# Gating the output weights on GpSimd, scaling the means' products on ScalarE, ordering the first gate and up products by part, and one index load moved ahead

### Which function is being tuned?

```python
mod = (_silu(c) @ wmod).reshape(2, 6, 1, 512)
sa, ca, ga, sb, cb, gb = (mod[:, i] for i in range(6))
ga = (2 * (ga >= 0) - 1) * jnp.maximum(jnp.abs(ga), 0.25)     # gb likewise
h = _layernorm(x) * (1 + ca) + sa                             # x: (2, 2048, 512)
q, k, v = (_heads(h @ w.T + b) for w, b in ((q_w, q_b), (k_w, k_b), (v_w, v_b)))   # 16 heads of 32
qp, kp = elu(q) + 1.0, elu(k) + 1.0
kv = einsum('bhsd,bhse->bhde', kp, v)
z = einsum('bhsd,bhd->bhs', qp, kp.sum(axis=2))[..., None]
attn = einsum('bhsd,bhde->bhse', qp, kv) / (z + 1e-6)
x = x + ga * (merge(attn) @ o_w.T + o_b)
h = _layernorm(x) * (1 + cb) + sb
gate, up = h @ lut[gate_idx].T, h @ lut[up_idx].T             # 1376 inner columns
x = x + gb * ((silu(gate) * up) @ lut[down_idx].T)
```

### What does the change do?

- `ow_gated`: GpSimd multiplies the four chunks of the output weights by `ga_row` after it has added the output bias to the core's own rows, and `mean_out` waits for that. ScalarE then writes `m_sb` from the mean products with a per-row scale; before, VectorE did that with both factors. ScalarE's load of the Silu table comes behind these four operations.
- The four chunks of modulated rows have four buffers (`ke` and `kr`) instead of two, so ScalarE no longer waits for `h2_done`.
- VectorE makes the high and low parts in the order H0 L0 H1 H2 L1 H3 L2 L3, and TensorE's first gate and up products take the high parts of all chunks first, for both, and then the low ones.
- The load of the second job's indices is issued ahead of the load of the first modulation weights.
- The constant lists that place the lookup's steps are other ones; two of the residual parts of `h` go from TensorE and ScalarE to VectorE (`REST_ON_PE` 8 to 6 ones), and the high halves of jobs 9, 13 and 14 go to ScalarE, that of job 16 to VectorE (`HIGH_ON_ACT`).

```diff
--- before.py
+++ after.py
@@ -74,16 +74,16 @@
 WARM_MEAN, WARM_ROWS, WARM_GATE = 4, 7, 8
 
 
-HIGH_ON_ACT = [1, 1, 0, 1, 1, 0, 0, 0, 0, 0, 1, 1, 0, 0, 0, 1, 1]
-REST_ON_PE = [1, 1, 1, 1, 1, 1, 1, 0, 1, 0, 0, 0]
+HIGH_ON_ACT = [1, 1, 0, 1, 1, 0, 0, 0, 0, 1, 1, 1, 0, 1, 1, 1, 0]
+REST_ON_PE = [1, 1, 1, 1, 0, 1, 0, 0, 0, 0, 1, 0]
 DVE_PRE = [3, 4, 4, 5, 9, 11, 12, 13, 14]
-DVE_TILE = [14, 14, 16, 20, 20, 20, 21, 23, 23, 27, 27, 28, 29, 29, 29, 33, 33, 33, 33, 35, 37, 39, 39, 41, 42, 43, 45, 46, 46, 47, 49, 49]
-DVE_CHAIN = [49, 50, 51, 52, 52, 52, 53, 53]
-DVE_FFN = [55, 56, 57, 57, 61, 62, 63, 63, 65, 69, 69, 69, 73, 73, 74, 77, 77, 81, 82, 82, 86, 86]
-ACT_PRE = [10, 10, 19, 21, 24, 26, 31]
-ACT_TILE = [31, 31, 35, 35, 39, 39, 39, 42, 47, 49, 50, 54, 54, 60, 60, 61, 63, 63, 66, 68, 71, 74, 76, 76, 80, 81, 85, 86, 90, 90, 91, 96]
-ACT_CHAIN = [96, 96, 99, 100]
-ACT_FFN = [100, 104, 106, 106, 111, 111, 116, 116, 117, 118, 125, 126, 129, 133, 138, 142, 142, 142, 147, 148, 153, 154]
+DVE_TILE = [15, 15, 15, 19, 19, 20, 20, 20, 22, 24, 25, 25, 25, 27, 27, 31, 33, 33, 33, 36, 36, 37, 38, 40, 40, 45, 48, 48, 48, 50, 50, 51]
+DVE_CHAIN = [51, 51, 52, 52, 53, 53, 53, 53]
+DVE_FFN = [54, 54, 58, 58, 58, 58, 62, 66, 66, 70, 70, 70, 70, 71, 76, 76, 82, 83, 83, 84, 84, 86]
+ACT_PRE = [11, 12, 19, 19, 27, 27, 32]
+ACT_TILE = [32, 32, 34, 35, 36, 39, 40, 40, 45, 46, 46, 48, 50, 51, 55, 56, 61, 63, 65, 65, 70, 71, 74, 74, 80, 86, 87, 87, 90, 90, 91, 93]
+ACT_CHAIN = [94, 94, 101, 101]
+ACT_FFN = [101, 103, 103, 103, 107, 108, 114, 114, 117, 121, 123, 129, 129, 134, 135, 135, 142, 142, 146, 154, 154, 154]
 
 
 USES = "CA_R CA_C MAXK SA_R SA_C MAXV BK_R BK_W MAXQ BV_R BV_W GA_R GA_W BQ_R BQ_C CB_R CB_C SB_R SB_C MAXH GB_R GB_W".split()
@@ -226,8 +226,8 @@
         k_psum, v_psum, k_relu, k_exp, kp_done, v_done, kv_done = sems("k_psum v_psum k_relu k_exp kp_done v_done kv_done")
         q_psum, q_neg, q_read, q_exp, qp_done, zk_ready, att_done, attT_done, attT_read, head_in_ready = sems(
             "q_psum q_neg q_read q_exp qp_done zk_ready att_done attT_done attT_read head_in_ready")
-        m_done, m_read, z_done, z_read, rec_done, spread_done, qn_done, o_done, xob_done, x1_done, ob_ready = sems(
-            "m_done m_read z_done z_read rec_done spread_done qn_done o_done xob_done x1_done ob_ready")
+        m_done, m_read, z_done, z_read, rec_done, spread_done, qn_done, o_done, xob_done, x1_done, ob_ready, ow_gated = sems(
+            "m_done m_read z_done z_read rec_done spread_done qn_done o_done xob_done x1_done ob_ready ow_gated")
         stats2_raw, stats2_done, ve2_done, xn2_done, x2T_done, h2_full, h2_hi, h2_done, scales2 = sems(
             "stats2_raw stats2_done ve2_done xn2_done x2T_done h2_full h2_hi h2_done scales2")
         gate_done, up_done, silu_g_done, hid_f_done, hid_hi_done, hid_done, down_done, y_scaled = sems(
@@ -288,6 +288,10 @@
             at = D_AT + j * HID if kind == "down" else 2 * j * UNIT
             both = F[0:r, at:at + w * UNIT].bitcast(F16).rearrange("p (w n) -> p w n", w=w)
             return both[:, :, 0:n], both[:, :, n:2 * n]
+
+        def h2_rows(c):
+
+            return (ke, kr)[c // 2][:, c % 2]
 
         def first_leaf(u):
             return u % 2
@@ -318,8 +322,8 @@
             sp.dma_start(ct[:], cT).then_inc(c_in, 16)
             sp.dma_start(lut_f[:], lut.partition_broadcast(P)).then_inc(lut_in, 16)
             load_index(0)
+            load_index(1)
             load_mod(mod_a, M_CA)
-            load_index(1)
             load_x(0)
             sp.dma_start(raw[W_K], chunked(kwT)).then_inc(raw_in[W_K], 16)
             load_mod(mod_b, M_SA)
@@ -408,6 +412,9 @@
             pool.wait_ge(xn_done, GROUPS * TILES)
             for t in range(TILES):
                 pool.tensor_tensor(own_x[:, t], own_x[:, t], obga[:], ALU.add).then_inc(xob_done, 1)
+            pool.wait_ge(ow_in, 16)
+            for k in range(KC):
+                pool.tensor_tensor(ow[:, k], ow[:, k], ga_row[:], ALU.mult).then_inc(ow_gated, 1)
             pool.wait_ge(xT_done, KC * GROUPS)
 
             pool.wait_ge(small_read, len(USES))
@@ -584,14 +591,15 @@
             leaves_to(ACT_CHAIN[1])
             act.wait_ge(attT_done, 1)
             act.activation(att_T.rearrange("p k n -> p (k n)"), bank[0][:], ACT.Copy).then_inc(attT_read, 1)
+            for c in range(KC):
+                act.wait_ge(m_done, c + 1)
+                act.activation(m_sb[:, c], m_bank[c][:], ACT.Copy, scale=ksq[:, c:c + 1]).then_inc(m_read, 1)
             act.activation(c1(C_WARM), ct[:, 0:1], ACT.Silu)
             leaves_to(ACT_CHAIN[2])
             act.wait_ge(scales2, 1)
             for c in range(KC):
                 act.wait_ge(x2T_done, KC * (TILES - 1) + c + 1)
-                if c >= 2:
-                    act.wait_ge(h2_done, c - 1)
-                act.activation(ke[:, c % 2], x2T_bank[c][:], ACT.Identity, scale=mod2[:, 0, c:c + 1], bias=mod2[:, 1, c:c + 1]).then_inc(h2_full, 1)
+                act.activation(h2_rows(c), x2T_bank[c][:], ACT.Identity, scale=mod2[:, 0, c:c + 1], bias=mod2[:, 1, c:c + 1]).then_inc(h2_full, 1)
 
             leaves_to(ACT_CHAIN[3])
 
@@ -951,10 +959,6 @@
             dve.tensor_tensor(att, att, head_out[:][:, None].to_broadcast([P, KC, P]), ALU.mult).then_inc(att_done, 1)
             look_to(DVE_CHAIN[0])
 
-            def mean_gated(c):
-                dve.wait_ge(m_done, c + 1)
-                dve.scalar_tensor_tensor(m_sb[:, c], m_bank[c][:], ksq[:, c:c + 1], ga_row[:], ALU.mult, ALU.mult).then_inc(m_read, 1)
-
             def normalised(t):
                 dve.wait_ge(spread_done, t + 1)
                 cut = qs[:, :, t * P:(t + 1) * P]
@@ -964,11 +968,7 @@
             dve.wait_ge(z_read, 1)
             dve.reciprocal(z_t, z_t).then_inc(rec_done, 1)
             look_to(DVE_CHAIN[2])
-            mean_gated(0)
-            normalised(0)
-            for c in range(1, KC):
-                mean_gated(c)
-            for t in range(1, TILES):
+            for t in range(TILES):
                 normalised(t)
             dve.wait_ge(xn_done, GROUPS * TILES)
 
@@ -985,11 +985,22 @@
                 dve.tensor_scalar(nm[:, 0, t:t + 1], mv[:, 0, t, 0:1], -1.0, None, ALU.mult)
                 dve.tensor_scalar(ve[:, 0, t:t + 1], mv[:, 0, t, 1:2], 1.0, LN_EPS, ALU.mult, ALU.add).then_inc(ve2_done, 1)
                 look_to(DVE_CHAIN[4 + t])
-            for c in range(KC):
+            def h2_high(c):
                 dve.wait_ge(h2_full, c + 1)
-                dve.tensor_copy(h2[:, 0, c], ke[:, c % 2]).then_inc(h2_hi, 1)
+                dve.tensor_copy(h2[:, 0, c], h2_rows(c)).then_inc(h2_hi, 1)
+
+            def h2_low(c):
                 dve.wait_ge(h2_hi, c + 1)
-                dve.tensor_tensor(h2[:, 1, c], ke[:, c % 2], h2[:, 0, c], ALU.subtract).then_inc(h2_done, 1)
+                dve.tensor_tensor(h2[:, 1, c], h2_rows(c), h2[:, 0, c], ALU.subtract).then_inc(h2_done, 1)
+
+            h2_high(0)
+            h2_low(0)
+            h2_high(1)
+            h2_high(2)
+            h2_low(1)
+            h2_high(3)
+            h2_low(2)
+            h2_low(3)
 
             def hid_full(j):
                 m, i = rows_of(j), j % 2
@@ -1203,7 +1214,7 @@
 
 
             pe.wait_ge(attT_read, 1)
-            pe.wait_ge(ow_in, 16)
+            pe.wait_ge(ow_gated, KC)
             pe.wait_ge(small_read, len(USES))
             def mean_out(c):
                 pe.matmul(m_bank[c][:], att_T[:, c], ow[:, c], start=True, stop=True, skip_group_check=True).then_inc(m_done, 1)
@@ -1239,10 +1250,22 @@
                 m, i = rows_of(j), j % 2
                 hi, lo = (part.rearrange("p (k n) -> p k n", k=KC) for part in looked_up(("gate", "up")[w], j))
                 for k in range(KC):
-                    if j == 0 and w == 0:
-                        pe.wait_ge(h2_done, k + 1)
                     last = three(bank[2 + w + 2 * i][0:m], (hi[:, k], lo[:, k]), (h2[:, 0, k], h2[:, 1, k]), k == 0, k == KC - 1)
                 return last
+
+            def first_gate_up():
+
+                words = [[part.rearrange("p (k n) -> p k n", k=KC) for part in looked_up(name, 0)] for name in ("gate", "up")]
+                for k in range(KC):
+                    pe.wait_ge(h2_hi, k + 1)
+                    for w, (hi, lo) in enumerate(words):
+                        pe.matmul(bank[2 + w][:], hi[:, k], h2[:, 0, k], start=(k == 0), stop=False, skip_group_check=True)
+                        pe.matmul(bank[2 + w][:], lo[:, k], h2[:, 0, k], start=False, stop=False, skip_group_check=True)
+                for w, done in enumerate((gate_done, up_done)):
+                    for k in range(KC):
+                        pe.wait_ge(h2_done, k + 1)
+                        last = pe.matmul(bank[2 + w][:], words[w][0][:, k], h2[:, 1, k], start=False, stop=(k == KC - 1), skip_group_check=True)
+                    last.then_inc(done, 1)
 
             def down_ready(j):
```

(3 more changed lines are left out.)

### What does the profiler show before the change?

The page is one execution under the profiler, slowest core; times in us unless marked ns, Lnnn a source line. Parts: engine busy times, 40 slices in busy tenths (PEclk is TensorE's granted clock), DMA queues, the critical chain, the costliest instruction groups (busy, mean ns, idle before and its releaser), DMA issues.

```text
span 314.5 us, 5543 instructions; the slowest of 8 cores (311.6 to 314.5 us)
## 1 busy us (share of the span) xinstructions
PE 263.6 (84%) x2211; PEld 125.6 (40%) x2211; DVE 276.8 (88%) x390; ACT 245.3 (78%) x290; POOL 64.7 (21%) x91
## 2 busy tenths in 40 slices
PE   0226259879959999999999996999899999998994
PEld 0023222344424544555544444444344444443441
DVE  2599998999999976999999779995999999999955
ACT  6887968999996799699989889501799698697730
POOL 4050033000190008500000200035022122105123
PEclk9999576999995999999999999999999999999998
DMA  5999996000000000630000000000000000000003
GB/s 113 309 340 299 220 320 206 33 0 2 2 2 1 2 2 0 216 121 20 12 7 13 6 0 2 19 0 0 2 6 0 0 3 0 1 0 2 0 0 133
DMA packets 11273, 18.99 MB, mean 60 GB/s; under 512 B 1040, under 2 KB 3184, under 8 KB 11248
## 3 DMA queue, kind: packets, MB, share of 16 engines
q1 hardware_dynamic: 11248, 18.64, 19.6%
HBM read 17.59 MB, written 1.05 MB: 59 GB/s over the span
## 4 chain that ended last, share of the span: by engine, by line
PE 38%; DVE 29%; ACT 17%; issue 7%; POOL 4%; DMA 3%; SPq 1%; DVEq 0%; ACTq 0%; POOLq 0%
DVE leaves L702 15%; ACT leaves L511 10%; PE bank L1018 8%; PE bank L1019 8%; PE bank L1020 8%; PE bank L1227 4%; DMA index_ring<-in_gu 3%; POOL xh L402 3%; PE bank L1132 2%; DVE ffn_words L744 2%; DVE stats L650 2%; ACT w_split L478 2%; PE bank L1087 2%; PE bank L1036 2%; DVE w_split L1000 1%
## 5 line engine op out<-in xcount | busy, mean ns | idle before, releaser
L511 ACT ACTIVATE leaves<-bit_masks,lut_s,lut_step 128x1024 f32<-128x1024 uint8 (+2 forms) x136 | 154.5, 1197 | 6.9 <-DVE leaves L702 5.3
L702 DVE COPY_PREDICATED leaves<-bit_masks,leaves 128x2048 f32<-128x2048 uint8 (+2 forms) x68 | 127.7, 1878 | 1.2
L1018 PE MATMUL bank<-w_split,h_all 128*128 128x512 f16 x128 | 51.1, 399 | 3.7 <-DVE h_all L661 3.7
L1019 PE MATMUL bank<-w_split,h_all 128*128 128x512 f16 x128 | 50.7, 396 | 0.0
L1020 PE MATMUL bank<-w_split,h_all 128*128 128x512 f16 x128 | 50.4, 394 | 0.0
L1018 PE MATMUL bank<-h_all,ffn_words 128*128 128x512 f16 (+1 forms) x88 | 33.4, 379 | 0.8 <-DVE h_all L992 0.8
L1019 PE MATMUL bank<-h_all,ffn_words 128*128 128x512 f16 (+1 forms) x88 | 33.4, 379 | 0.0
L1020 PE MATMUL bank<-h_all,ffn_words 128*128 128x512 f16 (+1 forms) x88 | 33.4, 379 | 0.0
L430 POOL TENSOR_TENSOR w_split<-w_split 128x512 f16<-128x512 f32 (+1 forms) x11 | 18.9, 1717 | 68.0 <-ACT w_split L603 68.0
L394 POOL TENSOR_TENSOR rstd<-ve,half 128x4 f32<-128x4 f32 x4 | 7.2, 1800 | 93.1 <-DVE ve L657 93.1
L702 DVE COPY_PREDICATED leaves<-index_ring,leaves 128x1024 f32<-128x1024 uint8 (+2 forms) x17 | 22.7, 1336 | 1.0
(11 more groups left out here) (164 smaller groups left out, 423.4 us busy)
## 6 DMA issues: line engine op xcount, KB each, us to landing
ffn_words<-in_wmod SPq DMA_DIRECT2D x6, 1024.0 KB, 16.4
xg<-in_x SPq DMA_DIRECT2D x4, 1024.0 KB, 13.2
index_ring<-in_gu SPq DMA_DIRECT2D x10, 128.0 KB, 8.6
ffn_words<-in_kwT SPq DMA_DIRECT2D x1, 1024.0 KB, 13.4
ffn_words<-in_vwT SPq DMA_DIRECT2D x1, 1024.0 KB, 16.3
ffn_words<-in_qwT SPq DMA_DIRECT2D x1, 1024.0 KB, 14.7
xg<-in_owT SPq DMA_DIRECT2D x1, 1024.0 KB, 10.4
out<-xg SPq DMA_DIRECT2D x4, 256.0 KB, 2.1
```

The source lines that it names most:

```text
L511: act.activation(leaf[0:r, leaf_slot(u, k), 0:w * n], mask[0:r, u % 2, 0, 0:w * n], ACT.Identity, scale=lut_step[0:r, k:k + 1], bias=lut_s ...
L702: dve.copy_predicated(out[:, :, 0:w * n], on.to_broadcast([r, kept, w * n]), data[:, :, 0:w * n]).then_inc(picked, 1)
L1018: pe.matmul(dst, a_hi, b_hi, start=start, stop=False, skip_group_check=True)
L1019: pe.matmul(dst, a_hi, b_lo, start=False, stop=False, skip_group_check=True)
```

### How long did it take before?

| | before |
|---|---|
| median of 3 runs | 316.1 us (315.59 to 316.19) |
| profiled execution, its own time | 316.29 us |
| span of the profile (slowest core) | 314.5 us (cores 311.6 to 314.5) |
| TensorE busy | 263.6 us (84%) |
| VectorE busy | 276.8 us (88%) |
| ScalarE busy | 245.3 us (78%) |
| GpSimd busy | 64.7 us (21%) |
| chain that ended last | PE 38%, DVE 29%, ACT 17%, issue 7%, POOL 4%, DMA 3% |

### What was expected?

VectorE and ScalarE were taken as busy 94 to 98% from 60 to 100 us, with TensorE waiting on VectorE at the first gate product. Gains 2 + 0.7 + 1.4 = 4.1 us gave 312.0 us, range 308.5 to 315.5.

### Did it help?

The edit cost 1.9% of the run time.

The changed kernel took 322.35 us (median of 4 runs, 321.41 to 322.58) against 316.14 us before, a ratio of 1.0187 with a 95% interval of 1.0165 to 1.0209: slower by 1.9%, where 312.0 us had been forecast.

What follows compares the result with a forecast made beforehand.

Steps and rivals of the forecast that it cites:

- The gating on GpSimd is hidden in its long idle time: Gating of the output weights on GpSimd: said to be hidden in GpSimd's idle time; no term in the sum.
- 2 us for start and tiles together: Start and tiles: earlier index load starts statistics about 1 us sooner, lookup steps leave the first four tiles; 2 us together.
- 0.7 us in the chain after attention: Chain after attention: fewer leaves before ScalarE's z copy, no pick before VectorE's reciprocal; spread products start about 0.7 us sooner.
- 1.4 us at the first gate and up products, since VectorE is full behind it: First gate and up products: high parts first ends up's product some 2.2 us sooner; 1.4 us counted, VectorE being full.
- The strongest other side: Tiles 4 to 7: five more VectorE lookup steps delay minima and next norm, TensorE waits; 318 us, slower 0.10.

### Why was the prediction wrong?

**The main cause.** The change makes VectorE late at points where TensorE needs it at once, in two independent ways, and each costs about 5 us by itself. GpSimd's four gating operations run beside VectorE's lookups and stretch them: with the gating and the scaling alone the kernel before went from 315.75 to 320.67 us, because 6.3 us of VectorE's operations took 10.0 us, and TensorE then waited 3.15 us and ran twelve products at half its clock. The new placing of lookup steps does the other half: with the new lists alone the kernel took 320.94 us for 316.07 us. Together they cost 6.2 us (322.35 us for 316.14 us) and not 10 us: they meet in one wait (when the key-value sums are read, the median core is 5.2 us late with the one, 6.1 us with the other and 9.3 us with both), and the changed kernel's feed-forward net is 0.9 us shorter than with the lists alone.

**"The gating on GpSimd is hidden in its long idle time."** The prediction put this term at nothing; it is the step that failed worst. GpSimd's own time was indeed free: nothing waited for the gated weights. But VectorE's operations beside the gating did not keep their times. In the changed kernel a pair of picks, a subtraction and a minimum of VectorE beside the gating took 4.72, 2.28 and 1.48 us; with the gating moved some 10 us later they took 3.84, 1.23 and 0.43 us, and TensorE's wait behind them fell from 5.8 to 2.8 us. The Trainium skill, GPSIMD Engine Reference, section "Key points", says that GpSimd shares its SBUF interfaces with VectorE and contends with instructions that have two SBUF inputs or run in a 2-port mode. By that rule the picks, which read two tensors, can be slowed, and the traces agree, with 4.72 us for 3.84 us; which mode the casts and the minimum ran in no run here shows, but they were slowed too. The trace before had the sign of it (GpSimd's normalising of the second and the third group and its adding of the output bias, then VectorE's cast and masks beside that adding, and the same cast and masks later with GpSimd idle):

```profile
46.57 3.02 POOL L402 TENSOR_SCALAR xh<-xg,rstd,nmr 128x512 f32<-128x512 f32 x4
86.56 8.49 POOL L402 TENSOR_SCALAR xh<-xg,rstd,nmr 128x512 f32<-128x512 f32 x4
123.93 6.37 POOL L410 TENSOR_TENSOR xg<-xg,obga 128x512 f32<-128x512 f32 x4
```

```profile
124.97 1.62 DVE L734 CAST ffn_words<-leaves 128x1024 f16<-128x1024 f32 x1
126.52 3.93 DVE L696 TENSOR_SCALAR bit_masks<-index_ring 128x256 uint32<-128x256 uint32 x3
...
142.28 0.69 DVE L734 CAST ffn_words<-leaves 128x1024 f16<-128x1024 f32 x1
...
143.83 0.68 DVE L696 TENSOR_SCALAR bit_masks<-index_ring 128x256 uint32<-128x256 uint32 x3
```

GpSimd's four normalising operations took 3.0 us in one group and 8.5 us in the next, where a pair of picks ran beside them, and while it added the output bias, VectorE's cast took 1.62 us for 0.69 us. The prediction asked only whether GpSimd had time.

**"2 us for start and tiles together."** Moving the index load and the lookup steps was to give 2 us by the end of the tiles; there the changed kernel was 9.3 us late, and with the new lists alone it was 6.1 us late. The start came, and somewhat better than forecast: VectorE's statistics began at 14.07 us for 15.76 us, where 1 us had been expected. The tiles took that back and more. GpSimd's norm of the third group starts 1.1 us sooner on the median core, but now two pairs of VectorE's picks lie beside it where there was one; its four operations take 11.2 us for 8.5 us, it ends 1.6 us later, and TensorE waits 6.9 us for 3.7 us: the median core's TensorE was some 1.6 us ahead of the kernel before when it came to this wait and 2.0 us behind it after it. That the picks stretch the norm is read from the traces; no run changed this alone. In the fourth group the first chunk's residual part (the low half of `h`) had moved from TensorE and ScalarE to VectorE, where it stands behind a pair of picks, a subtraction and a minimum, 8.5 us of work beside the gating. With that part alone put back in the changed kernel the wait was gone, and the kernel took 320.2 us for 322.35 us. The prediction counted steps per tile and the share of busy time; it did not ask where, inside a tile, a product of TensorE stands behind a VectorE operation without slack (slack is the time by which a result is ready before it is needed).

**The clock behind a wait was left out.** On seven cores of the changed kernel the wait for the residual part was 3.3 to 5.8 us, and the granted clock of the following 8 us was 0.63 to 0.83; on the eighth it was 2.7 us, the clock stayed at 1.00, and this core read its key-value sums 5.8 us before the slowest one and spanned 314.7 us for 320.6 us. So of these 5.8 us the longer wait is 3.1 us, and the other 2.7 us go with the clock (twelve products at 0.43 us for 0.22 us are 2.5 us). The two are not tied to one length of wait: with the lists alone and with the gating later, waits of 2.7 and 2.8 us left the clock whole on most cores and lowered it on two each. It can also fall elsewhere: with the gating later, the slowest core ran at 0.50 from 200 to 205 us, in the chain after attention, which took 31.5 us there for 28.7 us.

**"0.7 us in the chain after attention."** The mechanism was right and the size a little off: the chain got 0.5 us shorter, and all of it is the lists' (fewer leaves ahead of ScalarE's copy of z, no pick ahead of VectorE's reciprocal), as the lists alone gave the same 0.5 us (28.7 us for 29.2 us from reading the key-value sums to the first high part of `h2`). Scaling the means on ScalarE gave nothing: with it and the gating alone the chain took 29.2 us, as before.

**"1.4 us at the first gate and up products, since VectorE is full behind it."** From the first high part of `h2` to the last write the changed kernel took 90.2 us for 92.0 us, a gain of 1.8 us. With the lists alone it was 91.1 us, and with everything but the lists 92.6 us: the new order, with the four buffers that came with it, gave 0.9 us on top of the new lists and nothing without them. So half of the gain is the lists'. That VectorE eats part of it fits the traces: VectorE finished the last lookup at 311.75 us for 303.02 us on the slowest cores, 6.3 us ahead of the last write for 8.9 us.

**The strongest other side.** The prediction named VectorE's delay in the middle tiles as the way to lose, at 318 us and with a chance of 0.10. The kind was right; it had neither the contention with GpSimd nor the clock in its price, and so it came out 4 us too low, and the range ended at 315.5 us. It also misread the lists: VectorE does five more lookup steps over all the tiles behind the first four (31 for 26), and in tiles 4 to 7 only one more (11 for 10). What the runs show to have hurt is where single operations stand.

**What stays open.** The new lists' loss was not split further than the wait for the norm and the wait for the residual part, and no run kept the old lists with the gating in a place that costs nothing. With the gating moved some 10 us later in the changed kernel, it stretched VectorE's masks and a cast without a new wait of TensorE, and the time was 321.2 us, about that of the new lists alone. What makes the clock fall on one core and not on another behind equal waits stays open too.

### What carries over to other kernels?

Work that moves to an idle engine is priced by what it does to its neighbours: look in the trace for the same VectorE operation with and without GpSimd beside it (here 0.69 and 1.62 us for one cast), and carry the difference along VectorE's queue to the next place where TensorE needs it. Where an engine is busy nearly all the time ahead of such a place, its slack there (0.6 us here), and not its share of the span, says what a delay costs. And a new wait of TensorE can bring the low clock behind it, which, where it came, cost nearly as much as the wait (2.5 us behind one of 3.15 us).

### What did the runs show of the hardware?

One of GpSimd's normalising operations (128x512 floats) took 0.76 us in the second group, where VectorE ran mostly small operations beside it, and up to 5.05 us in the third, beside VectorE's picks, with the new lists. In the other direction, beside GpSimd's gating or its adding of the output bias, VectorE's minimum of 128x512 went from 0.42 to 1.50 us, a cast of 128x1024 from 0.69 to 1.62 us, a pick of 128x1024 from 1.36 to 2.15 us, and the three mask operations, small as they are, from 0.69 us to 3.93 us together. So a light operation of VectorE was held up for several times as long as it lasts by itself, while a pair of picks of 3.8 us became only a quarter longer.
